# Order of TensorE's work in the first attention: units turned and multiplied by pairs, with four buffers of turned probabilities

**Profiler page.** The page is one execution under the profiler, slowest core; times in us unless marked ns, Lnnn a source line. Parts: engine busy times, 40 slices in busy tenths (PEclk is TensorE's granted clock), DMA queues, the critical chain, the costliest instruction groups (busy, mean ns, idle before and its releaser), DMA issues.

```text
span 113.0 us, 2509 instructions; the slowest of 8 cores (111.0 to 113.0 us)
## 1 busy us (share of the span) xinstructions
PE 103.6 (92%) x949; PEld 75.8 (67%) x953; DVE 72.0 (64%) x179; ACT 62.9 (56%) x143; POOL 52.2 (46%) x79
## 2 busy tenths in 40 slices
PE   5999699999999889999799998999899998999870
PEld 2347258787779568679567784565599996686560
DVE  0068556977976775768957915566462468597552
ACT  2444825967858690078898031650374949899400
POOL 8400998999999100620902002570779986000000
PEclk9999999999999999999999999999999999999998
DMA  2999999992050000000000000000008982000002
GB/s 53 172 204 297 217 240 225 422 339 108 8 122 3 9 0 0 3 0 6 0 0 0 0 6 0 0 0 6 0 0 167 221 198 44 6 0 0 0 0 70
DMA packets 4489, 8.88 MB, mean 79 GB/s; under 512 B 973, under 2 KB 2509, under 8 KB 4350
## 3 DMA queue, kind: packets, MB, share of 16 engines
q1 hardware_dynamic: 3630, 7.82, 26.7%
q10 hardware_dynamic: 656, 0.46, 1.8%
q0 software_dynamic: 192, 0.46, 1.7%
HBM read 6.42 MB, written 0.20 MB: 59 GB/s over the span
## 4 chain that ended last, share of the span: by engine, by line
PE 73%; DMA 6%; DVE 6%; issue 4%; POOL 4%; ACT 3%; SPq 2%; DVEq 0%; POOLq 0%
PE ps L396 11%; PE ps L454 10%; DMA xb<-in_xb_dram 6%; PE ps L757 5%; PE ps L444 5%; PE ps L609 4%; PE ps L819 4%; PE ps L474 3%; PE ps L808 3%; PE ps L785 2%; PE ps L543 2%; PE ps L652 2%; PE ps L679 2%; PE ps L823 2%; PE ps L796 1%
## 5 line engine op out<-in xcount | busy, mean ns | idle before, releaser
L1318 ACT ACTIVATE prob<-ps,nmax 128x256 f32<-128x256 f32 x48 | 19.8, 478 | 6.7 <-DVE nmax L936 6.3
L936 DVE TENSOR_REDUCE nmax<-ps 128x2 f32<-128x512 f32 x24 | 15.8, 681 | 9.3 <-PE ps L444 3.5
L396 PE MATMUL ps<-onesb 128*128 128x512 bf16 (+1 forms) x73 | 19.7, 412 | 1.7 <-POOL onesb L1476 1.3
L454 PE MATMUL ps<-tri,prob 128*128 128x128 f32 x96 | 15.3, 282 | 0.5 <-ACT prob L1318 0.5
L396 PEld LDWEIGHTS ps<-onesb 128*128 128x128 bf16 x77 | 7.6, 106 | 9.9 <-issue 3.5
L454 PEld LDWEIGHTS ps<-tri,prob 128*128 128x128 f32 x96 | 10.5, 141 | 2.8 <-ACT prob L1318 1.4
L1546 POOL TENSOR_TENSOR rs<-vv,mhalf 128x2 f32<-128x2 f32 (+1 forms) x5 | 3.2, 646 | 7.4 <-DVE vv L1022 7.3
L474 PE MATMUL ps<-probT,va 128*32 128x64 f32 x192 | 5.2, 225 | 0.9 <-DVE probT L945 0.9
L1587 POOL TENSOR_TENSOR w<-w 128x576 f32<-128x576 f32 x3 | 4.2, 1416 | 4.0 <-DVE yhat L1215 4.0
L444 PE MATMUL ps<-khl,qmhl 32*128 32x256 f32 x72 | 5.6, 292 | 0.0
L1562 POOL TENSOR_TENSOR a<-a,tri 128x768 f32<-128x768 f32 x2 | 2.9, 1470 | 5.2 <-DVE a L1104 5.2
(11 more groups left out here) (281 smaller groups left out, 280.5 us busy)
## 6 DMA issues: line engine op xcount, KB each, us to landing
w<-in_w_dram SPq DMA_DIRECT2D x1, 1728.0 KB, 16.6
qst<-q3m SPq DMA_DIRECT2D x7, 128.0 KB, 3.3
w<-in_w1a_dram SPq DMA_DIRECT2D x1, 672.0 KB, 12.8
xa<-in_xa_dram SPq DMA_DIRECT2D x2, 256.0 KB, 4.8
rows<-in_rows_dram SPq DMA_DIRECT2D x1, 486.0 KB, 11.6
wina<-in_wina_dram SPq DMA_DIRECT2D x1, 451.0 KB, 7.3
winb<-in_winb_dram SPq DMA_DIRECT2D x2, 225.5 KB, 9.3
w<-in_w1b_dram SPq DMA_DIRECT2D x1, 341.2 KB
```

Source lines behind the costliest of these rows:

```text
L396: nc.tensor.matmul(ps[:, bank, 0:n], onesb[:, 0:128], onesb[:, 0:n], start=True, stop=True)
L454: last = nc.tensor.transpose(ps[:, turn_bank(n), kc * 256 + i * 128:kc * 256 + (i + 1) * 128], prob[:, n % 3, i * 256 + kc * 128:i * 256 + ...
L936: nc.vector.tensor_reduce(nmax[:, n % 4, :], ps[:, score_bank(n), :].rearrange("p (a n) -> p a n", a=2), AX.X, ALU.max, negate=True).then_ ...
L1318: last = nc.scalar.activation(prob[:, n % 3, i * 256:(i + 1) * 256], ps[:, score_bank(n), i * 256:(i + 1) * 256], ACT.Exp, bias=nmax[:, n ...
```

**Old kernel.**

| what | value |
|---|---|
| time, median of 3 runs | 114.69 us (114.24 to 114.75) |
| the profiled execution's own time | 114.87 us |
| its span, slowest core | 113.0 us (cores 111.0 to 113.0) |
| TensorE matmul busy in the span | 103.6 us (92%) |
| VectorE, ScalarE, GpSimd busy | 72.0, 62.9, 52.2 us |
| TensorE busy from 22.4 to 30.0 us | 7.60 of 7.60 us |
| TensorE busy from 37.0 to 41.6 us | 3.65 of 4.60 us |
| chain of waits: `turn` (L454) | 10% of the span |
| chain of waits: scores (L444) | 5% of the span |
| chain of waits: value products (L474) | 3% of the span |

**Task.**

```python
def tok(x, qkv_w, qkv_b, proj_w, proj_b):          # first attention, x is (8, 1024, 192)
    # HEADS 12, HEAD_DIM 16, nw = 4 windows of L = 256 tokens
    qkv = (x @ qkv_w.T + qkv_b).reshape(B, L, nw, 3, HEADS, HEAD_DIM)
    qkv = jnp.transpose(qkv, (3, 0, 4, 2, 1, 5))
    q, k, v = (qkv[0], qkv[1], qkv[2])
    q = q.reshape(B, HEADS, nw, 4, L // 4, HEAD_DIM).max(axis=3)      # 64 queries a window
    logits = jnp.einsum('bhwqd,bhwkd->bhwqk', q, k) * HEAD_DIM ** -0.5
    attn = jax.nn.softmax(logits, axis=-1)
    o = jnp.einsum('bhwqk,bhwkd->bhwqd', attn, v)
    return jnp.transpose(o, (0, 3, 2, 1, 4)).reshape(B, -1, 192) @ proj_w.T + proj_b

def reference(x, ...):
    h = tok(x, ...)                                 # the change lies here
    h = h + state_space_block(layernorm(h), ...)    # conv, scan, gate, norm, projection
    return h + routed_attention_and_mlp(layernorm(h), ...)
```

**Modification.** TensorE now takes the units in pairs: it turns both units of pair m, multiplies both units of pair m-1 with the values, and issues the scores of pair m+2; the four blocks of the value projection stand at the end of rounds m = 0, 1, 2 and 4 of the six. `probT` has four buffers in place of three, and a copy waits for the products of four units before in place of three. The orders of ScalarE and VectorE, the three buffers of `prob` and the two banks of turned units stay.

```diff
--- before.py
+++ after.py
@@ -87,7 +87,7 @@
         VB = (7, 6, 7, 0)
         K1B, Q1B = (4, 3), (7, 6)
 
-        VALUES_AT, COPY_V_AFTER = {5: 2, 8: 3}, {5: 2, 8: 3}
+        VALUES_AT, COPY_V_AFTER = {1: 1, 2: 2, 4: 3}, {5: 2, 8: 3}
         FB = 5
         QB, KB = (2, 4), (3, 0)
 
@@ -140,7 +140,7 @@
 
         va = sb("va", [128, N // 128, H, 32])
         prob = sb("prob", [128, 3, 512])
-        probT = sb("probT", [128, 3, 512])
+        probT = sb("probT", [128, 4, 512])
         nmax = sb("nmax", [128, 4, 2])
         oT = sb("oT", [128, G3, L])
 
@@ -474,7 +474,7 @@
                         last = nc.tensor.matmul(
                             ps[32 * j:32 * j + 32, OB1[w % 2], r * QW:(r + 1) * QW],
                             va[:, 2 * w + kc, HEADS[4 * r + j], :],
-                            probT[:, n % 3, kc * 256 + j * QW:kc * 256 + (j + 1) * QW],
+                            probT[:, n % 4, kc * 256 + j * QW:kc * 256 + (j + 1) * QW],
                             start=(kc == 0), stop=(kc == 1), tile_position=(0, 32 * j))
                 last.then_inc(pv_done, 1)
 
@@ -496,36 +496,38 @@
             score_pair(1)
             project_q(Q1B, 1, (0,))
             pe.wait_ge(tri_in, 16)
-            for n in range(U):
-                pe.wait_ge(exp_done, n + 1)
-                if n < 2:
-                    pe.wait_ge(k_low, n + 3)
-                else:
-                    wait_copied(n - 2)
-                turn(n)
-                if n == 0:
+            for m in range(U // 2):
+                for n in (2 * m, 2 * m + 1):
+                    pe.wait_ge(exp_done, n + 1)
+                    if m == 0:
+                        pe.wait_ge(k_low, n + 3)
+                    else:
+                        wait_copied(n - 2)
+                    turn(n)
+                if m:
+                    pv1(2 * m - 2)
+                    pv1(2 * m - 1)
+                if m == 0:
                     project_q(Q1B, 1, (1,))
+                if m == 1:
+                    pe.wait_ge(q_low, 4)
+                    pe.wait_ge(k_low, 4)
+                if m + 2 < U // 2:
+                    score_pair(m + 2)
+                if m == 0:
                     pe.wait_ge(wv_low, 2)
                     pe.wait_ge(q_pooled, 3)
                     values(0, 0)
                     values(0, 1)
-                if n == 3:
-                    pe.wait_ge(q_low, 4)
-                    pe.wait_ge(k_low, 4)
-                if n % 2 and n + 3 < U:
-                    score_pair((n + 3) // 2)
-                if n == 1:
-                    pe.wait_ge(q_pooled, 4)
-                    values(1, 0)
-                    values(1, 1)
-                if n in VALUES_AT:
-                    if VALUES_AT[n] == 2:
+                if m in VALUES_AT:
+                    if m == 1:
+                        pe.wait_ge(q_pooled, 4)
+                    if m == 2:
                         pe.wait_ge(o_read, 1)
-                    values(VALUES_AT[n], 0)
-                    values(VALUES_AT[n], 1)
-                if n >= 1:
-                    wait_copied(n - 1)
-                    pv1(n - 1)
+                    values(VALUES_AT[m], 0)
+                    values(VALUES_AT[m], 1)
+            wait_copied(U - 2)
+            pv1(U - 2)
             wait_copied(U - 1)
             pv1(U - 1)
 
@@ -940,9 +942,9 @@
                 if not by_vector(n):
                     return
                 dve.wait_ge(t_done, n + 1)
-                if n >= 3:
-                    dve.wait_ge(pv_done, n - 2)
-                nc.vector.tensor_copy(probT[:, n % 3, :], ps[:, turn_bank(n), :]).then_inc(pt_v, 1)
+                if n >= 4:
+                    dve.wait_ge(pv_done, n - 3)
+                nc.vector.tensor_copy(probT[:, n % 4, :], ps[:, turn_bank(n), :]).then_inc(pt_v, 1)
 
             def unit_copy3(n):
                 if not by_vector(U + n):
@@ -1324,9 +1326,9 @@
                 if by_vector(n):
                     return
                 act.wait_ge(t_done, n + 1)
-                if n >= 3:
-                    act.wait_ge(pv_done, n - 2)
-                nc.scalar.activation(probT[:, n % 3, :], ps[:, turn_bank(n), :], ACT.Copy).then_inc(pt_a, 1)
+                if n >= 4:
+                    act.wait_ge(pv_done, n - 3)
+                nc.scalar.activation(probT[:, n % 4, :], ps[:, turn_bank(n), :], ACT.Copy).then_inc(pt_a, 1)
 
             def unit_copy3(n):
                 if by_vector(U + n):
```

**Forecast.** TensorE was taken to bound the stage, so only its waits counted: 2 x 1.2 + 1.1 + 3 x 0.5 us, less 0.5 for an earlier wait and 0.6 for switches, about +3.9, giving 118.5 us, range 116.4 to 120.2.

**Outcome.** The kernel now needs 6.2% more time.

The changed kernel takes 121.66 us (median of 6 runs, 120.86 to 124.44) where the kernel before takes 114.67 us (median of 6, 114.24 to 114.75): a ratio of 1.0625, 95% interval 1.0568 to 1.0682. The ratio and its interval go by the four fast runs of the six, so the ratio is not quite the quotient of the two medians (1.061). Its profiled execution took 121.87 us, with a span of 120.0 us on the slowest core. Which cores lose TensorE's clock, and where, differs between executions of this kernel, so its times spread wider than those of before.

A forecast was written before the change was run, and what follows sets the result against it.

The forecast's parts named there:

- The side: Whole kernel: predicted slower with chance 0.88, same 0.05, faster 0.07.
- the sum: Attention stage: 2 x 1.2 + 1.1 + 3 x 0.5 us of waits, less 0.5 and 0.6, about +3.9 us.
- switches: TensorE's changes between turns and value products: pairing leaves out half, giving back some 0.1 us a pair, 0.6 in all.
- the second and the fourth block of the value projection: The pair's second turn after each block needs ScalarE's exponential and copy, leaving TensorE idle about 1.2 us each.
- the turns of units 1, 3 and 9: The early second turn and the turns of units 3 and 9 cost about 0.5 us each, one copy's size.
- the last product: Stage end: VectorE divides the third window's heads before copying the last unit; TensorE idle 1.5 us, 0.42 before.
- nothing behind the stage takes up the delay: After the stage: no slack seen, since the projection waits for the last products.

**Why the prediction was wrong.**

Forecast were 118.5 us, range 116.4 to 120.2, and slower; measured are 121.66 us. The side was right, the time lay above the range.

**The main cause of the loss** is that TensorE's new order was not followed by the queues of ScalarE and VectorE, which run strictly in order. When both queues too were put into the new order (ScalarE copies unit 1 ahead of the first block of values and the other blocks behind units 3, 6 and 9; VectorE divides a window's heads behind the copies of units 5, 8 and 11) and nothing else was changed, the kernel took 114.05 us against 121.66, and against 114.45 for the kernel before in the same session (ratio 0.9965, interval 0.994 to 0.999). ScalarE's queue alone brought it to 116.22 us, VectorE's alone to 119.75 (117.61 in the one execution in which every core kept its full clock).

**The step that failed: the sum took TensorE's clock as constant.** It added waits and took off switches, at the durations of the kernel before, and put a fall of the clock at nothing without a reason. But the waits let the granted clock fall: on seven of the eight cores it averaged 0.957 to 0.982, down to 0.50 for several microseconds at a time, and a value-projection matmul then started every 0.21 us instead of 0.11. With the waits filled by 25 products on constants and nothing else changed, the clock stayed at 0.995 or above on every core of the profiled execution, and the time was 119.4 us, inside the range that was forecast: 2.0 to 2.3 us of the 7 are the clock's. The Trainium skill, in "TensorE: Matmul & The Clock Gate", section "What's actually happening", says that the throttled state is the default and that activity releases it; this case agrees, with the 2.0 to 2.3 us that pure filler gave back.

**Where the waits arise** was foreseen: behind the second and the fourth block of the value projection, where ScalarE copies values, then exponentiates, then copies the turned unit; at the turns of units 1, 3 and 9 (a turn is TensorE's transposition of one unit's probabilities); and at the last product, where VectorE first divides the third window's heads. On the one core that kept its clock (span 115.6 us, 111.3 before) the waits stood just there.

**Their size was somewhat too small.** Forecast were 1.2 us twice, 1.5 at the end, and 0.5 for each of the three others, 5.4 in all; that core measured 1.45 twice, 1.65, and 0.63, 0.78 and 0.46, together 6.42. The two behind the value blocks were undersized because the first turn of a pair covers only 0.42 us of ScalarE's chain (27.58, the end of the value block, to 28.00), not the 0.58 taken from a turn that a product follows, and because another 0.14 us pass between the end of ScalarE's copy and the second turn (29.31 to 29.45). The three of 0.5 were the size of one copy and not a chain worked out, so that they came near is partly luck: the turn of unit 1 waited for a part of the keys that VectorE prepares, not for a copy.

**The switches gave back more than forecast.** Forecast were 0.6 us; TensorE's busy time in the stage fell by 1.13 us on that core (21.10 to 19.97), and by 1.56 against the same 21.10 on the slowest core with both queues reordered. Two turns take 0.97 us and two units' products 0.58 from start to start when they stand together (core 7 of the kernel after, 32.70 to 33.67 to 34.25), where singly they took 0.58 and 0.36 each: 1.55 instead of 1.88 a pair. The Trainium skill, in "TensorEngine Tiling (Array Packing)", section "Key Properties", says that a change of tiling mode drains TensorE; turns use the whole array and value products tiles of 32 columns, and the 0.33 us a pair agrees with it. So does the kernel before: on its slowest core a turn took 0.58 us to the next start when value products followed (32.41 to 32.99) and 0.41 when a block of the value projection did, which uses the whole array too (35.21 to 35.62).

**So the sum at full clock was nearly right and the rest was missing:** 5.66 us more idle time less 1.13 us is +4.53 us in the stage on that core, where +3.9 were forecast. In part that is luck, as two errors offset each other: the waits were forecast about 1 us too small, the gain from switches about 0.5 us too small. The clock that the other cores lost then added the 2.0 to 2.3 us.

**That nothing behind the stage takes up the delay** held: with the waits filled at full clock the whole kernel was 4.95 us longer, about the 4.53 of the stage.

**What to carry to other kernels.**

When one engine's order is changed, write the queues of its partners down beside it and move their instructions in the same edit: here 7.6 us (121.66 to 114.05) hung on where four copies of values and three divisions stand in two other queues. A copy that serves a late consumer must not stand in front of an exponential or a copy that the next turn needs; the sign in a profile is an engine that is not the bottleneck idling in front of one line (6.0 us here, at the copies of values) while the bottleneck waits for a later line of the same queue. And where new waits on TensorE are forecast, put a fall of its clock into the range too: the full clock of the stage before (1.00) was that of a stage almost without waits, and here 6.42 us of waits in 26.39 brought a loss of another 2.0 to 2.3 us.

**What the runs showed of the hardware.**

- The clock fell although no single wait was long: on the slowest core the longest wait of TensorE in the stage was 1.45 us, on any core 1.65. Where the fall shows differs. On the slowest core it came while TensorE was fully busy again (0.65 from 33.0 to 33.5 us); on core 2 it came inside the last wait, with TensorE idle (1.00 from 42.5 to 43.0 us, 0.82 from 43.0 to 43.5, 0.50 from 43.5 to 44.0). That it comes from the waits is shown by two changes to this kernel. With the waits filled, and with most of them removed by the order of the two queues, the mean clock stayed at 0.993 or above on every core in every execution, as in the kernel before. The same page of the Trainium skill on the clock gate, in "A second HAM failure mode: psum-queue depth-cycling", tells of a clock that swings because TensorE idles briefly and often between groups of matmuls; this trace looks alike, with six waits of 0.46 to 1.45 us on the slowest core.
- Cores that run the same program lost it at different places, and one not at all: core 7 kept 1.000 where core 3 fell to 0.957 on average, a difference of 4.4 us in span. What decides this between cores was not tried; in other executions of the same kernel it was other cores that kept it.
